# The second attention's logits: ReLU on ScalarE and the causal part cleared on GpSimd, in place of one VectorE step

**Trace summary.** The page is one execution under the profiler, slowest core; times in us unless marked ns, Lnnn a source line. Parts: engine busy times, 40 slices in busy tenths (PEclk is TensorE's granted clock), DMA queues, the critical chain, the costliest instruction groups (busy, mean ns, idle before and its releaser), DMA issues.

```text
span 264.6 us, 5475 instructions; the slowest of 8 cores (262.8 to 264.6 us)
## 1 busy us (share of the span) xinstructions
PE 253.6 (96%) x1887; PEld 127.1 (48%) x1887; DVE 213.4 (81%) x555; ACT 152.3 (58%) x216; POOL 134.1 (51%) x258
## 2 busy tenths in 40 slices
...
GB/s 121 246 107 96 86 62 3 72 51 62 60 5 1 9 90 26 61 62 2 3 62 58 27 98 2 3 0 4 0 0 4 1 0 2 20 2 16 7 18 21
DMA packets 12040, 10.37 MB, mean 39 GB/s; under 512 B 4398, under 2 KB 11246, under 8 KB 11886
## 3 DMA queue, kind: packets, MB, share of 16 engines
...
HBM read 3.12 MB, written 0.52 MB: 14 GB/s over the span
## 4 chain that ended last, share of the span: by engine, by line
PE 72%; DVE 15%; POOL 4%; issue 4%; ACT 2%; DMA 1%; DVEq 0%; ACTq 0%
PE c_bank L1656 20%; PE g_bank L1463 19%; PE s_bank L1640 11%; PE m_bank L1463 11%; PE s_bank L1488 3%; PE s_bank L1463 2%; DVE shift L1247 2%; PE c_bank L1488 2%; DMA bn_col<-bn_pack 1%; DVE ln_stats L1177 1%; POOL ln_r L795 1%; DVE o_tmp L1407 1%; DVE hid_lo L1289 1%; ACT probs L946 1%; DVE y_tmp L1322 1%
## 5 line engine op out<-in xcount | busy, mean ns | idle before, releaser
L946 ACT ACTIVATE probs<-s_bank,exp_scale 128x1024 f32<-128x1024 f32 x64 | 71.1, 1111 | 37.1 <-PE s_bank L1640 34.9
L1247 DVE TENSOR_REDUCE shift<-m_bank 128x2 f16<-128x1020 f32 x60 | 73.2, 1221 | 20.0 <-PE m_bank L1463 19.1
L1656 PE MATMUL c_bank<-probs,xn 128*64 128x512 f32 (+1 forms) x256 | 64.6, 609 | 0.0
L813 POOL TENSOR_TENSOR z_all<-z_whole,z_all 128x512 f16<-128x512 f32 x16 | 18.6, 1174 | 41.7 <-ACT z_whole L911 41.6
L795 POOL TENSOR_TENSOR ln_r<-ln_var,minus_half 128x4 f32<-128x4 f32 x16 | 16.6, 1038 | 34.6 <-DVE ln_var L1182 34.6
L1656 PEld LDWEIGHTS c_bank<-probs,xn 128*64 128x64 f32 (+1 forms) x256 | 14.6, 135 | 27.8 <-issue 26.0
L1640 PE MATMUL s_bank<-q_both,k_twice 64*128 64x512 f16 x128 | 24.7, 383 | 0.4 <-ACT probs L946 0.2
L1640 PE MATMUL s_bank<-q_shift,k_one 64*128 64x512 f16 x128 | 24.3, 376 | 0.0
L1463 PE MATMUL m_bank<-k_twice,q_both 64*128 64x510 f16 x112 | 21.6, 382 | 0.5 <-DVE shift L1247 0.5
L819 POOL TENSOR_TENSOR y_tmp<-y_tmp 128x256 f32<-128x256 f32 x14 | 10.1, 725 | 19.5 <-DVE y_tmp L1322 19.5
L1488 PE MATMUL s_bank<-idb 128*128 128x128 bf16 x211 | 16.9, 243 | 1.6 <-POOL idb L717 1.6
...
## 6 DMA issues: line engine op xcount, KB each, us to landing
...
```

What stands on the lines that cost most here:

```text
L813: g.tensor_tensor(z_all[:, k, 1, :], z_whole[k % 2][:], z_all[:, k, 0, :], ALU.subtract).then_inc(heads_lo_in.sem, 1)
L946: a.activation(probs[m % PROBS][:], s_pair[:], ACT.Exp, scale=exp_scale[:, of:of + 1]).then_inc(probs_ready.sem, 1)
L1247: v.tensor_reduce(to, max_banks(b, m)[:, :, 0:T], axis=AX, op=ALU.max, negate=True).then_inc(max_ready.sem, 1)
L1656: last = t_.matmul(c_bank[s * D:(s + 1) * D, :], xn1[b % 2][0:keys, j, :], probs[q % PROBS][0:keys, s, :], start=j == 0, stop=j == NB - 1, ...
```

**Starting point.**

| what | value |
|---|---|
| median time of 3 runs | 266.34 us |
| the profiled execution's own time | 266.28 us |
| its span (slowest of 8 cores; 262.8 to 264.6) | 264.6 us |
| busy, TensorE matmuls | 253.6 us, 96% |
| busy, VectorE | 213.4 us, 81% |
| busy, ScalarE | 152.3 us, 58% |
| busy, GpSimd | 134.1 us, 51% |
| chain that ended last | PE 72%, DVE 15%, POOL 4%, issue 4%, ACT 2% |
| ScalarE copy out of PSUM, 128x512 f32 (`context`) | 596 ns mean of 16 |

**Task.**

```python
h = tok(x)                              # sign convolution and batch norm, 512 -> 510 tokens, 64 channels
h = h + attention(layernorm(h))         # 8 heads, softmax
h = h + mixture(layernorm(h))           # GELU, 8 experts, top 1
z = layernorm(h)
q, k, v = z @ Wq.T, z @ Wk.T, z @ Wv.T
logits = einsum("bld,bmd->blm", q, k)
logits = where(causal_mask, 0.0, logits)        # m > l is cleared
attn = relu(logits) / row_counts[:, None]
h = h + einsum("blm,bmd->bld", attn, v) @ Wo.T
h = h + experts(layernorm(h))           # router, 6 experts of 3 layers, top 2
```

**Patch.** ScalarE now applies the ReLU and writes the logits tile from PSUM to `att_t`. GpSimd then clears the cells above the diagonal in the tile's own 128x128 block, in place; the other blocks have nothing to clear. `av` waits for the four clearings. The tile `causal` and the two GpSimd instructions that made it are gone. All five tables of steps are replaced by new ones, which differ in many places; below are the parts from about 190 us on that hold the steps spoken of here, and the code in full.

```diff
@@ PE_STEPS @@
...
-hid@2 ctx@3.12 scores@3.13 e1@0.0 av@1 gate@2 scores@3.14 y@2.0 y@2.1 scores@3.15 ctx@3.13 ctx@3.14 ctx@3.15 y@2.2
-e1@0.1 vo@3.0 sums@3.0 vo@3.1 y@2.3 vo@3.2 vo@3.3 e1@0.2 xt4@1 e2@0.0 e2@0.2 rh@1 e1@1.0 o@0.0 rl@1 o@0.1 e1@1.1 xt2@3
-o@0.2 hid@3 o@0.3 e2@1.0 warm@2.30 gate@3 y@3.0 xt3@2 y@3.1 y@3.2 zl@2 y@3.3 e1@1.2 lg@2.0 lg@2.1 vl@2 lg@2.2 lg@2.3
-e2@1.2 warm@2.8 o@1.0 av@2 xt3@3 warm@2.7 zl@3 vl@3 o@1.1 o@1.2 lg@3.0 lg@3.1 lg@3.2 warm@2.4 xt4@2 o@1.3 rh@2 e1@2.0
-e1@2.1 lg@3.3 rl@2 e1@2.2 av@3 e2@2.0 e2@2.2 warm@2.12 o@2.0 o@2.1 o@2.2 xt4@3 o@2.3 rh@3 e1@3.0 e1@3.1 e1@3.2 rl@3
-e2@3.0 e2@3.2 ol@3.0 ol@3.1 ol@3.2 osum@3.1
...
+e1@0.0 hid@2 e1@0.1 ctx@3.12 scores@3.13 av@1 gate@2 y@2.0 scores@3.14 y@2.1 scores@3.15 ctx@3.13 ctx@3.14 ctx@3.15
+y@2.2 e1@0.2 vo@3.0 sums@3.0 vo@3.1 y@2.3 vo@3.2 vo@3.3 xt4@1 e2@0.0 e2@0.2 rh@1 e1@1.0 o@0.0 e1@1.1 rl@1 e1@1.2 o@0.1
+xt2@3 warm@2.7 hid@3 o@0.2 e2@1.0 o@0.3 warm@2.14 gate@3 y@3.0 y@3.1 xt3@2 y@3.2 zl@2 y@3.3 e2@1.2 lg@2.0 lg@2.1
+lg@2.2 lg@2.3 o@1.0 vl@2 warm@2.4 av@2 xt3@3 o@1.1 zl@3 vl@3 o@1.2 o@1.3 lg@3.0 lg@3.1 lg@3.2 warm@2.6 xt4@2 lg@3.3
+rh@2 e1@2.0 e1@2.1 rl@2 e1@2.2 av@3 e2@2.0 e2@2.2 warm@2.12 o@2.0 o@2.1 xt4@3 o@2.2 rh@3 e1@3.0 e1@3.1 o@2.3 rl@3
+e1@3.2 e2@3.0 e2@3.2 ol@3.0 ol@3.1 ol@3.2 osum@3.1
@@ DVE_STEPS @@
...
-gate@2 gate_end@2 route_end@0 centre4@1 y@2.0 y@2.1 parts4@1 y@2.2 sums@3.0 vo@3.0 vo@3.1 y@2.3 vo@3.2 vo@3.3
-moments3@2 moments2@3 o@0.0 centre2@3 parts2@3 rl@1 o@0.1 o@0.2 route@1 hid@3 centre3@2 parts3@2 gate@3 o@0.3
-gate_end@3 y@3.0 y@3.1 y@3.2 zl@2 y@3.3 lg@2.0 lg@2.1 moments3@3 lg@2.2 lg@2.3 route_end@1 centre3@3 parts3@3 o@1.0
-av@2 moments4@2 zl@3 centre4@2 parts4@2 o@1.1 o@1.2 lg@3.0 lg@3.1 lg@3.2 o@1.3 lg@3.3 rl@2 route@2 av@3 moments4@3
-route_end@2 centre4@3 parts4@3 o@2.0 o@2.1 o@2.2 o@2.3 rl@3 route@3 route_end@3 o@3.0 o@3.1 o_last@3
...
+y@2.2 sums@3.0 vo@3.0 vo@3.1 y@2.3 vo@3.2 vo@3.3 moments3@2 moments2@3 o@0.0 centre2@3 centre3@2 parts2@3 rl@1 o@0.1
+route@1 hid@3 parts3@2 gate@3 o@0.2 gate_end@3 y@3.0 o@0.3 y@3.1 y@3.2 zl@2 y@3.3 moments3@3 route_end@1 centre3@3
+parts3@3 o@1.0 av@2 moments4@2 o@1.1 centre4@2 zl@3 parts4@2 o@1.2 o@1.3 rl@2 route@2 av@3 moments4@3 route_end@2
+centre4@3 parts4@3 o@2.0 o@2.1 o@2.2 rl@3 o@2.3 route@3 route_end@3 o@3.0 o@3.1 o_last@3
@@ ACT_STEPS @@
...
-exp@3.11 xt2@2 context@3.2 exp@3.12 hid@2 exp@3.13 second_exp@0 e1@0.0 gate_exp@2 exp@3.14 exp@3.15 context@3.3 e1@0.1
-e1@0.2 xt4@1 e2@0.0 e2@0.1 e2@0.2 rh@1 e1@1.0 router_exp@1 xt2@3 e1@1.1 hid@3 second_exp@1 gate_exp@3 e2@1.0 xt3@2
-e2@1.1 zl@2 e1@1.2 vl@2 e2@1.2 xt3@3 zl@3 vl@3 xt4@2 rh@2 router_exp@2 e1@2.0 e1@2.1 e1@2.2 second_exp@2 e2@2.0 e2@2.1
-e2@2.2 xt4@3 rh@3 e1@3.0 e1@3.1 e1@3.2 router_exp@3 e2@3.0 e2@3.1 e2@3.2 second_exp@3 out@3.1 store_last@3
...
+router_exp@0 exp@3.10 shift@3.3 exp@3.11 lg@1.0 lg@1.1 lg@1.2 xt2@2 lg@1.3 second_exp@0 context@3.2 exp@3.12 hid@2
+e1@0.0 exp@3.13 gate_exp@2 e1@0.1 exp@3.14 exp@3.15 context@3.3 e1@0.2 xt4@1 e2@0.0 e2@0.1 e2@0.2 e1@1.0 rh@1 e1@1.1
+router_exp@1 xt2@3 e1@1.2 hid@3 e2@1.0 e2@1.1 second_exp@1 gate_exp@3 xt3@2 zl@2 e2@1.2 lg@2.0 lg@2.1 lg@2.2 lg@2.3
+vl@2 xt3@3 zl@3 vl@3 lg@3.0 lg@3.1 lg@3.2 xt4@2 rh@2 lg@3.3 e1@2.0 router_exp@2 e1@2.1 e1@2.2 second_exp@2 e2@2.0
+e2@2.1 e2@2.2 xt4@3 rh@3 e1@3.0 e1@3.1 e1@3.2 e2@3.0 router_exp@3 e2@3.1 e2@3.2 second_exp@3 out@3.1 store_last@3
@@ POOL_STEPS @@
...
-root4@1 y@2.0 y@2.1 y@2.2 vo@3.0 y@2.3 vo@3.2 root2@3 root3@2 o@0.0 o@0.1 y@3.0 o@0.2 y@3.2 o@0.3 root3@3 o@1.0
-root4@2 o@1.1 o@1.2 o@1.3 root4@3 o@2.0 o@2.1 o@2.2 o@2.3 o@3.0
...
+mask@0.0 mask@0.1 root2@1 z_low@3.0 z_low@3.1 mask@0.2 mask@0.3 z_low@3.2 z_low@3.3 root4@0 y@1.0 y@1.1 y@1.2 y@1.3
+vo@2.0 root3@1 vo@2.1 vo@2.2 vo@2.3 root2@2 mask@1.0 mask@1.1 mask@1.2 mask@1.3 y@2.0 root4@1 y@2.1 y@2.2 vo@3.0 y@2.3
+vo@3.2 root2@3 root3@2 o@0.0 o@0.1 o@0.2 y@3.0 o@0.3 y@3.2 mask@2.0 mask@2.1 mask@2.2 mask@2.3 root3@3 o@1.0 root4@2
+o@1.1 mask@3.0 mask@3.1 o@1.2 mask@3.2 mask@3.3 o@1.3 root4@3 o@2.0 o@2.1 o@2.2 o@2.3 o@3.0
...
@@ -356,7 +357,6 @@
         ones32 = sb("ones32", [D, P])
         top = sb("top", [H0, 1])
         peak = sb("peak", [H0, H0])
-        causal = sb("causal", [P, 512])
         row_no = sb("row_no", [P, NB], I32)
         row_scale = sb("row_scale", [P, NB])
         rank_i = sb("rank_i", [P, E0], I32)
@@ -544,6 +544,7 @@
         experts0_in = signal("experts0_in", NB)
         late_lo_in = signal("late_lo_in")
         logits_in = signal("logits_in", NB)
+        logits_masked = signal("logits_masked", NB)
         late_contexts_in = signal("late_contexts_in")
         h3_ready = signal("h3_ready")
         router_offsets = signal("router_offsets")
@@ -736,10 +737,6 @@
                 g.memset(vo_blocks[:], 0.0).then_inc(vo_spread, 1)
                 g.memset(r_hid[:], 0.0)
                 link(g.memset(rw2_rows[:], 0.0))
-                link(g.memset(causal[:], 1.0))
-
-                link(g.affine_select(out=causal[:], in_=causal[:], compare_op=ALU.is_ge, fill=0.0, base=0,
-                                     pattern=[[1, 512]], channel_multiplier=-1))
                 link(g.iota(row_no[:], pattern=[[P, NB]], base=0, channel_multiplier=1))
                 link(g.iota(rank_i[:], pattern=[[-1, E0]], base=E0, channel_multiplier=0))
                 g.memset(ones_rows[:], 1.0)
@@ -840,6 +837,13 @@
                     pool.wait_ge(h3_ready.sem, h3_ready.at(b - 2))
                 tree(po_mix, y_tmp[k % 2], E0, h1[b % 2][:, k], h2[b % 2][:, k], h2_ready.sem(b, k))
 
+            def mask(b, k):
+
+                pool.wait_ge(logits_in.sem, logits_in.at(b, k))
+                mine = att_t[:, k, k * P:(k + 1) * P]
+                g.affine_select(out=mine, in_=mine, compare_op=ALU.is_ge, fill=0.0, base=0, pattern=[[1, P]],
+                                channel_multiplier=-1).then_inc(logits_masked.sem, 1)
+
             def add_out(b, k):
 
                 pool.wait_ge(experts1_in.sem, experts1_in.at(b, k))
@@ -850,7 +854,7 @@
 
             steps = {"consts": more_consts, "signs": signs, "split_rows": split_rows, "vo_first": vo_first_off,
                      "split_weights": split_weights, "split_mixture": split_mixture, "z_low": head_low, "vo": add_heads,
-                     "y": add_mixture, "o": add_out, **{f"root{i}": inverse_root(i) for i in (1, 2, 3, 4)}}
+                     "y": add_mixture, "mask": mask, "o": add_out, **{f"root{i}": inverse_root(i) for i in (1, 2, 3, 4)}}
             for what, b, k in steps_of(POOL_STEPS):
                 steps[what](b, k)
 
@@ -978,6 +982,13 @@
                     act.wait_ge(logits_ready.sem, logits_ready.at(b - 1, NB - 1))
                 a.activation(zl_t[:, 0, :], bank("zl", b)[:], ACT.Copy, scale=ZS).then_inc(late_hi_in.sem, 1)
 
+            def logits_relu(b, k):
+                act.wait_ge(logits_ready.sem, logits_ready.at(b, k))
+                if k == 0 and b >= 1:
+
+                    act.wait_ge(late_contexts.sem, late_contexts.at(b - 1))
+                a.activation(att_t[:, k, k * P:512], bank("lg", b, k)[:, 0:512 - k * P], ACT.Relu).then_inc(logits_in.sem, 1)
+
             def values(b, k):
                 act.wait_ge(values_ready.sem, values_ready.at(b))
                 if b >= 1:
@@ -1034,7 +1045,7 @@
 
             steps = {"out": out_last, "store_last": store_last, "bn_rows": batch_norm_rows, "xq": x_columns, "xt1": rows1, "xt2": rows2, "xt3": rows3, "xt4": rows4, "z": head, "z_whole": head_whole, "stack": stack_keys,
                      "shift": shift_out, "exp": exp, "context": context_out, "hid": hidden, "gate_exp": exp_gate,
-                     "zl": late_high, "vl": values, "rh": router, "router_exp": exp_router,
+                     "zl": late_high, "vl": values, "lg": logits_relu, "rh": router, "router_exp": exp_router,
                      "second_exp": exp_second, "e1": layer1, "e2": layer2}
 
             exp_ready = False
@@ -1334,15 +1345,6 @@
                 v.scalar_tensor_tensor(out=zl_t[:, 1, :], in0=bank("zl", b)[:], scalar=ZS, in1=zl_t[:, 0, :],
                                        op0=ALU.mult, op1=ALU.subtract).then_inc(late_lo_in.sem, 1)
 
-            def causal_relu(b, k):
-                dve.wait_ge(logits_ready.sem, logits_ready.at(b, k))
-                if k == 0 and b >= 1:
-
-                    dve.wait_ge(late_contexts.sem, late_contexts.at(b - 1))
-                wide_ = 512 - k * P
-                v.scalar_tensor_tensor(out=att_t[:, k, k * P:512], in0=bank("lg", b, k)[:, 0:wide_], scalar=0.0,
-                                       in1=causal[:, 0:wide_], op0=ALU.max, op1=ALU.mult).then_inc(logits_in.sem, 1)
-
             def late_add(b, k):
                 dve.wait_ge(late_contexts.sem, late_contexts.at(b))
                 v.tensor_tensor(av_tmp[:], bank("av", b)[:, 0:NB * D].rearrange("p (n d) -> p n d", n=NB),
@@ -1437,7 +1439,7 @@
```

(50 more changed lines are left out.)

34 lines of the change are left out of this document (18 added, 16 removed).

**Forecast.** TensorE was taken to bound the first attention, VectorE mostly the chain after about 200 us. A 2.0 us gain less 1.0 for hops and order, some 1.1 with the shorter set-up, gave 265.2 us, range 263.4 to 267.3.

**After the run.** Change in run time: +0.37%.

| kernel | median us | ratio to before, 95% | mean span of all cores |
|---|---|---|---|
| before | 266.67 (13 runs) | 1 | 263.91 (59 executions, timed beside the experiments) |
| new | 267.32 (13 runs) | 1.0037 (1.0026 to 1.0048) | 264.46 (13 executions) |

The new kernel is slower by 0.37%, about 1.0 us (the two medians lie 0.65 us apart). In some executions of any of these kernels, such as one of 300.11 us of the kernel before, the cores of one die show a lower clock and take 9 to 14% longer: the medians count them, while ratios, mean spans, counts of falls and longest times leave them out.

A forecast was written before the change was run, and what follows sets the result against it.

The forecast's parts named there:

- TensorE bounds the attention stretch: First attention, 150 to 170 us: TensorE busy all 20 us, so lighter VectorE work there should bring almost nothing.
- VectorE bounds the tail: After about 200 us the chain runs mostly through VectorE; removing its masked ReLU steps there should gain 1.6 to 2.4 us.
- the forecast's net of 1.1: Whole kernel: 2.0 us of gain less 1.0 us, some 1.1 us gained with the shorter set-up.
- The hop over GpSimd: Clearing on the path to TensorE: 0.3 us plus 0.1 hand-over, twice; 0.8 us against the gain, 0.2 for GpSimd's order.
- The shorter set-up: Set-up without the mask's making: counted into the some 1.1 us gained, with no size of its own.
- The way to a slower end: Attention stretch: three ReLUs, some 1.4 us, delay exponentials of sequences 2 and 3; TensorE waits about 1 us each; 267.3 us.
- the new tables' order adds spread: All five new tables of steps: their order was said only to add spread, with no size given.

**Why the prediction was wrong.**

**The main cause.** The new kernel is 0.37% slower because its tables order the work worse in two places: in the first 29 us, where the first exponential comes up to 0.9 us later on the latest core (29.1 in place of 28.2 us) and some cores' clock falls to half for 3.4 us near 28 us; and near 190 us, where 20 products of 64 columns and 24 of 8 columns follow each other with a wait of 0.14 us between, and some cores' clock falls too (22 of 104 cores had a fall in mid-run, 13 of 472 before). With the old order of all engines put back in the first 29 us, and two matmuls of 512 columns moved in between at the second place, the kernel took 266.73 us, a ratio of 0.9998 (0.9988 to 1.0007) to before, and 1 of 64 cores fell. Either mend alone, the front's or the other, left 1.0028 (1.0016 to 1.0041) and 1.0026 (1.0015 to 1.0037), hardly better than the new kernel's 1.0037 (1.0026 to 1.0048): the time is that of the slowest of eight cores, and the unmended place still supplies one.

The recorded spans bear this out. The slowest core's span, as a mean over the executions of a kernel, with all cores and with the cores that fell left out:

| kernel | all cores, us | without those that fell, us |
|---|---|---|
| before | 264.89 | 264.85 |
| new | 265.84 | 265.18 |
| old order up to 29 us alone | 265.57 | 264.66 |
| two matmuls moved alone | 265.50 | 265.25 |
| both | 264.76 | 264.76 |

So with the old front the whole loss was falls, and with the matmuls moved most of it was the later start of cores that did not fall. How the front's share divides between its later exponential and its falls is only indicated by these averages, as one edit undid both. It is not settled why the sparse stretch near 190 us, 3.2 us long, does so much more harm than the like one of 3.1 us in the kernel before, nor which of the steps reordered in the front delays the first exponential.

**TensorE bounds the attention stretch, so nothing is to be had there: half right.** The forecast read a busy TensorE as a stretch where the change could bring nothing, and gave the cost of reordering no term. The stretch from the first exponential to the last attention sums takes 172.7 to 173.0 us on cores without a fall, where it took 171.9 to 172.1. Of this 0.43 us is work that moved forward; the rest, some 0.4 us, is a cost of the new order whose place no run shows. Nor is VectorE's work free in this stretch because TensorE is busy: with the old VectorE step put back into the new tables, the stretch took 174.1 us, 1.1 to 1.4 us more.

**VectorE bounds the tail, so its relief is gain: right in kind, too large in size.** The tail, from the last attention sums to the end, shrank by 0.9 us on every core (64.5 to 63.6), near the forecast's net of 1.1. But 0.43 of it is that moved work, so the real gain is below 0.5 us. The forecast subtracted the durations of the removed steps (1.6 to 2.4 us) from the chain; VectorE stayed as full between 220 and 240 us as it was (18.67 us against 18.51), for other steps moved up. It also gave sequence 3 up to 0.5 us, from TensorE's one wait of that length for VectorE; that wait stands at 230.79 us, ahead of the product of sequence 2, whose two pieces the sum had already.

**The hop over GpSimd: the clearing right, the hop put too dear.** Forecast were 0.3 us a clearing and about 0.8 us for the hops, the way from ScalarE over GpSimd to TensorE, with 0.2 for their place in the order. A clearing took 0.29 us, and leaving all of them out, with the cells above the diagonal not cleared, saved 0.3 to 0.35 us a core, less than half of that. The forecast of 1.7 us of ReLUs for each sequence on ScalarE holds as well, from durations of 0.60, 0.49, 0.40 and 0.25 us.

**The shorter set-up: nothing.** The 1.1 us of GpSimd's work for the mask that went did not bring the first exponential forward: its second part began at 29.5 us, behind the first exponential (28.20 us on that core). With the old front put back and the mask still gone, the first exponentials came at 26.5 to 27.9 us, where before they came at 26.3 to 28.2.

**The way to a slower end that the forecast named did not happen.** It had ReLUs hold back exponentials, with TensorE waiting about 1 us each time. TensorE's waits for exponentials were 0.5 us in the whole run, where they were 0.2. That the step can cost shows where nothing was arranged, though by another way than held back exponentials: put into the old tables it took 273.31 us, ratio 1.0229 (1.0195 to 1.0263), with 0.99 us of waiting for clearings at one place in the tail and falls of the clock there.

**The step that failed**, then, is the sum's last one, "the new tables' order adds spread": five new tables were taken as noise around a sum made from one step, and got no term. Undoing them in the two places alone measured about 1.0 us (ratio 1.0037 to 0.9998), as much as the whole gain that was forecast. The other half of the miss is the gain itself, put at 2.0 us before the hops: with both places mended the kernel is only as fast as before, since the tail's 0.9 us is met by 0.8 to 1.0 us more in the stretch ahead of it. Step and tables also hang together: the old step in the new tables takes 270.57 us. And a sum over one core's chain has no place for a cost that strikes one core in five, when the slowest core is timed: that alone asked for a look at the clock and the density of TensorE's work in the stretches that the diff rewrites.

The Trainium skill, in "TensorE: Matmul & The Clock Gate", section "A second HAM failure mode: psum-queue depth-cycling", tells of a kernel whose clock swings between its two levels because TensorE idles briefly between groups of matmuls. This case agrees in kind: a wait of 1.22 us put near 190 us gave falls on 5 of 8 cores. But the new kernel's own falls near 190 us came with only 0.14 us of waiting, behind products of 64 and of 8 columns.
